# Keys and values of the linear attention computed in the edge loop instead of the node loop

## The diff under test

Keys, values, their squares, variances, scales and the product into `dots` leave the node loop. In the edge loop, one tile in 16 chunks, each step stands at a chunk of its own: keys (TensorE, chunk 3), copy and square (ScalarE, 8 and 10), values (TensorE, 12), copy and square (ScalarE, 17 and 18), variances (VectorE, 19), square root (ScalarE, 27), reciprocal, scale and scaled values (VectorE, 28 to 30), product (TensorE, 32). Keys and values share one PSUM bank and have two SBUF buffers each. `mixP` is made near the end of the edge loop (from chunk 818), and the mixing product, which was added to x in the edge loop, is made in the token stage and added there by VectorE, one row block of 128 nodes at a time. The edge loop still adds the bias `bout` to x and stores it. The ring of gathered chunks shrinks from 72 to 64. In the node loop, the PSUM banks of the transposes and of the table are doubled, the table of a tile is made one tile later, and the sort's steps are spread evenly over the 50 tiles.

```diff
-RING = 72
+RING = 64
...
             return (i - 12) // 4 if 12 <= i <= 12 + 4 * NE and i % 4 == 0 else None
+
+        def steps(i):
+
+            return range(i * len(STATES) // NT, (i + 1) * len(STATES) // NT)
...
-            def invert(i):
-                v.wait_ge(kstd_ready, i + 1)
-                v.reciprocal(kvr[:, :], kstd[:, :]).then_inc(kvr_ready, 1)
-
-            def scale_values(i):
-                k = i % 2
-                v.wait_ge(kvr_ready, i + 1)
-                v.tensor_tensor(scl[:, :], kvr[:, 0:MH], kvr[:, MH:2 * MH], ALU.mult).then_inc(scl_ready, 1)
-                v.wait_ge(scl_ready, i + 1)
-                if i >= 2:
-                    v.wait_ge(dt_done, i - 1)
-                v.tensor_tensor(vs[:, k, :].rearrange("p (h f) -> p h f", f=MF),
-                                vc[:, k, :].rearrange("p (h f) -> p h f", f=MF),
-                                bc(scl[:, :].unsqueeze(2), [TP, MH, MF]), ALU.mult).then_inc(vs_ready, 1)
...
-            def variances(i):
-                v.wait_ge(kv_copied, 4 * i + 4)
-                v.tensor_reduce(var[:, :], sq[:, i % 2, :].rearrange("p (h f) -> p h f", f=MF), axis=AX.X, op=ALU.add).then_inc(var_ready, 1)
...
             for i in range(NT):
-                sort_step(SLOTS * i)
+                todo = list(steps(i))
+                for n in todo[0:1]:
+                    sort_step(n)
                 if i + 1 < NT:
                     moments(i + 1)
-                if i >= 2:
-                    invert(i - 2)
+                for n in todo[1:2]:
+                    sort_step(n)
                 if i + 1 < NT:
                     aggregate(i + 1)
-                sort_step(SLOTS * i + 1)
-                if i >= 2:
-                    scale_values(i - 2)
                 deviation(i)
-                sort_step(SLOTS * i + 2)
+                for n in todo[2:3]:
+                    sort_step(n)
                 normalise(i)
-                sort_step(SLOTS * i + 3)
-                if i >= 1:
-                    variances(i - 1)
-            invert(NT - 2)
-            scale_values(NT - 2)
-            variances(NT - 1)
-            invert(NT - 1)
-            scale_values(NT - 1)
+                for n in todo[3:]:
+                    sort_step(n)
 
         @block.tensor
         def _(pe):
-            for q in range(4):
-                pe.matmul(DB[:, q * 128:(q + 1) * 128], g.zero[:, :], g.zero[:, :], start=True, stop=True)
 
             def sort_turn(n):
 
...
@@ -606,19 +556,17 @@
                 pe.matmul(BB[0:1, 0:n], g.ones[0:1, 0:1], row, start=False, stop=True).then_inc(bias_done, 1)
 
             for i in range(NT):
+                todo = list(steps(i))
+                if i >= 1:
+                    table(i - 1)
                 if expert_at(i) is not None:
                     bias(expert_at(i))
-                for a in range(3):
-                    sort_turn(SLOTS * i + a)
+                for n in todo[0:3]:
+                    sort_turn(n)
                 turn(i)
-                if i >= 2:
-                    product(i - 2)
-                table(i)
-                sort_turn(SLOTS * i + 3)
-                keys(i)
-                values(i)
-            product(NT - 2)
-            product(NT - 1)
+                for n in todo[3:]:
+                    sort_turn(n)
+            table(NT - 1)
...
+                todo = list(steps(i))
+                for n in todo[0:3]:
+                    sort_turn(n)
                 if i + 1 < NT:
                     deviation(i + 1)
+                features(i)
+                for n in todo[3:]:
+                    sort_turn(n)
                 if i >= 1:
-                    heads(i - 1)
-                keep(0, i)
-                keep(1, i)
+                    rows(i - 1)
                 if expert_at(i) is not None:
                     bias(expert_at(i))
-            heads(NT - 1)
+            rows(NT - 1)
...
@@ -873,17 +812,7 @@
             v.wait_ge(table, 5)
             v.tensor_copy(lrow, lowi).then_inc(lrow_ready, 1)
 
-            v.memset(dT[:, :, :], 0.0).then_inc(dz_ready, 1)
-            v.wait_ge(dz_ready, 1)
-            for h in range(2):
-                r = slice(64 * h, 64 * h + 64)
-                v.tensor_copy(dT[r, :, r], DB[r, :].rearrange("p (q c) -> p q c", q=4)[:, :, r]).then_inc(dt_ready, 1)
-            for q in range(2):
-                v.wait_ge(a_done, q + 1)
-                v.tensor_copy(mixA[:, 2 * q:2 * q + 2, :], (KB, TR)[q][:, :].rearrange("p (q c) -> p q c", q=2)).then_inc(a_ready, 1)
-            v.wait_ge(p_done, 1)
-            v.tensor_scalar(mixP[:, :, :], HB[:, :].rearrange("p (q c) -> p q c", q=2), 1.0 / N, None, ALU.mult).then_inc(p_ready, 1)
-
+            v.wait_ge(bout_in, 16)
...
@@ -942,9 +871,45 @@
                                 bc(w[:, m % 2, :].rearrange("p (h c) -> p h c", h=GH)[:, :, i].unsqueeze(2), [128, GH, HW]), ALU.mult).then_inc(wide_ready, 1)
 
             def base(u):
-                v.wait_ge(mixed_ready, u + 1)
                 v.wait_ge(xi_in[u % 6], 16 * (u // 6 + 1))
-                v.tensor_tensor(xi[:, u % 6, :], xi[:, u % 6, :], MB[u % 2][0:TP, 0:D], ALU.add).then_inc(base_made, 1)
+                v.tensor_tensor(xi[:, u % 6, :], xi[:, u % 6, :], boutbc[:, :], ALU.add).then_inc(base_made, 1)
+
+            def attention(u, n):
+
+                o = u - 1
+                if n == 6 and u < NT:
+                    base(u)
+                elif n == 3 and 0 <= o < NT:
+                    v.wait_ge(sq_ready, 2 * o + 2)
+                    v.tensor_reduce(var[:, :], sq[:, :].rearrange("p (h f) -> p h f", f=MF), axis=AX.X, op=ALU.add).then_inc(var_ready, 1)
+                elif n == 12 and 0 <= o < NT:
+                    v.wait_ge(kstd_ready, o + 1)
+                    v.reciprocal(kvr[:, :], kstd[:, :]).then_inc(kvr_ready, 1)
+                elif n == 13 and 0 <= o < NT:
+                    v.wait_ge(kvr_ready, o + 1)
+                    v.tensor_tensor(scl[:, :], kvr[:, 0:MH], kvr[:, MH:2 * MH], ALU.mult).then_inc(scl_ready, 1)
+                elif n == 14 and 0 <= o < NT:
+                    v.wait_ge(scl_ready, o + 1)
+                    v.wait_ge(v_copied, o + 1)
+                    vh = vc[:, o % 2, :].rearrange("p (h f) -> p h f", f=MF)
+                    v.tensor_tensor(vh, vh, bc(scl[:, :].unsqueeze(2), [TP, MH, MF]), ALU.mult).then_inc(vs_ready, 1)
+
+            def mix(c):
+                if c == MIX:
+                    v.memset(dT[:, :, :], 0.0).then_inc(dz_ready, 1)
+                elif c == MIX + 1:
+                    v.wait_ge(dz_ready, 1)
+                    v.wait_ge(dt_done, NT)
+                    for h in range(2):
+                        r = slice(64 * h, 64 * h + 64)
+                        v.tensor_copy(dT[r, :, r], DB[r, :].rearrange("p (q c) -> p q c", q=4)[:, :, r]).then_inc(dt_ready, 1)
+                elif c == MIX + 4:
+                    for q in range(2):
+                        v.wait_ge(a_done, q + 1)
+                        v.tensor_copy(mixA[:, 2 * q:2 * q + 2, :], (KB, TR)[q][:, :].rearrange("p (q c) -> p q c", q=2)).then_inc(a_ready, 1)
+                elif c == MIX + 8:
+                    v.wait_ge(p_done, 1)
+                    v.tensor_scalar(g.mixP[:, :, :], HB[:, :].rearrange("p (q c) -> p q c", q=2), 1.0 / N, None, ALU.mult)
 
             def left_scores(m):
                 v.wait_ge(hl_ready, 8 * m + 8)
...
-                        base(c // 16)
+                    if m >= 0:
+                        attention(c // 16, c % 16)
+                        mix(c)
             for c in range(NCH - LAG, NCH):
...
@@ -1067,29 +1033,48 @@
         @block.tensor
         def _(pe):
 
-            pe.wait_ge(dt_ready, 2)
             for q in range(4):
-                m = pe.matmul((KB, TR)[q // 2][:, (q % 2) * D:(q % 2 + 1) * D], dT[:, q, :], g.woT[:, q, :], start=True, stop=True)
-                if q % 2:
-                    m.then_inc(a_done, 1)
-            pe.wait_ge(a_ready, 2)
-            for k in range(2):
-                for q in range(4):
-                    m = pe.matmul(HB[:, k * D:(k + 1) * D], g.wq[:, q, k * 128:(k + 1) * 128], mixA[:, q, :],
-                                  start=(q == 0), stop=(q == 3))
-            m.then_inc(p_done, 1)
-            pe.wait_ge(p_ready, 1)
-            pe.wait_ge(bout_in, 16)
+                pe.matmul(DB[:, q * 128:(q + 1) * 128], g.zero[:, :], g.zero[:, :], start=True, stop=True)
             pe.wait_ge(split, 7)
             pe.wait_ge(bucket_in, 16)
 
-            def mixed(u):
-                pe.wait_ge(xt_in[u % 4], 16 * (u // 4 + 1))
-                if u >= 2:
-                    pe.wait_ge(base_made, u - 1)
-                for q in range(2):
-                    pe.matmul(MB[u % 2][0:TP, 0:D], xt[:, u % 4, q, :], mixP[:, q, :], start=(q == 0), stop=False)
```

(153 more changed lines are left out.)

19 lines of the change are left out of this document (4 added, 15 removed).

## What the kernel has to compute

```python
N, D, EDGES = 6250, 256, 100000        # nodes, features, edges
xn = layernorm(x)                      # [N, 256]

# graph attention, 4 heads of 64: softmax over the edges of each source node
h = (xn @ W).reshape(N, 4, 64)
e = leaky_relu((a_l * h).sum(-1)[src] + (a_r * h).sum(-1)[dst], 0.2)
gnn = segment_sum(segment_softmax(e, src)[:, :, None] * h[dst], src).reshape(N, 256)

# linear attention over all nodes, 8 heads of 64
q, k, v = split(xn @ Wqkv.T, 3)        # each [N, 512], split in heads
k, v = inst_norm(k), inst_norm(v)      # over the 64 of a head: mean 0, variance 1
dots = einsum('hnd,hne->hde', k, v)    # a sum over all nodes
mix = (einsum('hnd,hde->hne', q, dots) / N).reshape(N, 512) @ Wout.T + bout

x = x + gnn + mix
x = x + moe(layernorm(x))              # 8 experts 256 -> 512 -> 256, the top 2 for each node
```

## Baseline

| | |
|---|---|
| median of 3 runs | 2400.6 us (2391.14 to 2420.08) |
| profiled execution | 2420.88 us, span 2419.3 us |
| busy over the span | TensorE 1748.7, VectorE 1516.3, GpSimd 1123.9, ScalarE 1019.2 us |
| node loop | about 60 to 507 us |
| edge loop, gathers issued | 509.3 to 1603.5 us, 832 of them |
| tile of the node loop once the sort has ended | 6.03 us (variance reductions at 471.57, 478.00, 484.02, 490.05 us) |
| other VectorE operations of keys and values in a tile | reciprocal 0.25, product of scales 0.17, scaling 0.69 us |
| mixing product and its bias, one tile, edge loop | 1.03 and 0.69 us on TensorE |
| VectorE in the token stage, 1680 to 1800 us | 81.05 us busy of 120 |

### Its profile

The page is one execution under the profiler, slowest core; times in us unless marked ns, Lnnn a source line. Parts: engine busy times, 40 slices in busy tenths (PEclk is TensorE's granted clock), DMA queues, the critical chain, the costliest instruction groups (busy, mean ns, idle before and its releaser), DMA issues. The chain is left out here.

```text
span 2419.3 us, 39558 instructions
## 1 busy us (share of the span) xinstructions
PE 1748.7 (72%) x7440; PEld 1144.6 (47%) x7441; DVE 1516.3 (63%) x4199; ACT 1019.2 (42%) x3486; POOL 1123.9 (46%) x1165
## 2 busy tenths in 40 slices
PE   5688777945788687777778777775451699999950
PEld 4344444523455454454545454453441466666640
DVE  6997677654666666767666665766662355555534
ACT  0344444512555565655656565554440122222210
POOL 0000000047777777777777777740377233333330
PEclk9899889976666877877877777877555899999985
DMA  2311112144555555555555555471632222222228
GB/s 62 126 52 53 58 48 61 55 129 142 150 146 149 151 155 151 148 152 148 157 151 157 151 152 145 139 85 36 218 124 103 99 66 62 65 66 61 66 75 278
DMA packets 177334, 277.70 MB, mean 115 GB/s; under 512 B 44902, under 2 KB 127998, under 8 KB 176915
## 3 DMA queue, kind: packets, MB, share of 16 engines
q0 software_dynamic: 55584, 147.22, 22.5%
q1 hardware_dynamic: 108824, 113.91, 15.5%
q10 hardware_dynamic: 12764, 14.79, 1.8%
HBM read 216.34 MB, written 59.47 MB: 114 GB/s over the span
## 5 line engine op out<-in xcount | busy, mean ns | idle before, releaser
L854 POOL DMA_INDIRECT all_store<-table_d,edges_colidx x832 | 837.6, 1007 | 765.6 <-DVE edges_colidx L862 508.0
L1185 ACT ACTIVATE edge_spare<-all_store,edge_w 128x65 f32<-128x65 f32 x2496 | 627.4, 336 | 280.1 <-PE bank L1140 277.4
L1140 PE MATMUL bank<-edge_spare 128*128 128x260 f32 x1664 | 633.5, 516 | 10.5 <-DVE edge_spare L925 7.9
L1028 DVE TENSOR_TENSOR mix_acc<-mix_acc,bank 128x260 f32 x832 | 349.8, 420 | 300.6 <-PE bank L1140 217.1
L1140 PEld LDWEIGHTS bank<-edge_spare 128*128 128x128 f32 x1664 | 370.1, 248 | 95.1 <-ACT edge_spare L1185 24.0
L1566 POOL DMA_INDIRECT ys_d<-expert_y,expert_goali x106 | 106.1, 1001 | 277.6 <-DVE expert_y L1680 266.2
L1594 PE MATMUL bank<-all_store,expert_xsT 128*128 x424 | 203.3, 602 | 2.3 <-ACT expert_xsT L1633 1.1
L1608 PE MATMUL bank<-all_store,expert_hT 128*128 x848 | 200.7, 379 | 1.2 <-DVE expert_hT L1665 1.2
L1103 PE MATMUL bank<-edge_hl,edge_spare 128*128 x832 | 109.5, 182 | 124.4 <-issue 123.4
L1660 DVE TENSOR_TENSOR expert_hb<-bank,expert_b1bc 128x512 f32<-128x512 f32 x106 | 73.3, 691 | 193.9 <-issue 105.4
L1103 PEld LDWEIGHTS bank<-edge_hl,edge_spare 128*128 128x128 bf16 x832 | 79.3, 99 | 225.5 <-issue 205.6
(11 more groups left out here) (278 smaller groups left out, 2360.3 us busy)
## 6 DMA issues: line engine op xcount, KB each, us to landing
expert_xs<-xs_d SPq DMA_DIRECT2D x106, 128.0 KB
all_store<-table_d,edges_colidx POOLq DMA_INDIRECT x832
edges_sort<-lrow_d SPq DMA_DIRECT2D x26, 512.0 KB, 4.2
edge_lbc<-lrow_d SPq DMA_DIRECT2D x26, 512.0 KB, 4.4
table_d<-node_tab SPq DMA_DIRECT2D x50, 128.9 KB
token_tbase<-base_d SPq DMA_DIRECT2D x7, 896.0 KB
node_xin<-in_x SPq DMA_DIRECT2D x50, 125.0 KB
xnt_d<-node_xT SPq DMA_DIRECT2D x50, 125.0 KB, 2.5
```

The costliest lines, as they stand in the source:

```text
L854: pool.indirect_dma_start(gat[:, c % RING, :], None, g.table_d, bass.IndirectOffsetOnAxis(ap=g.colidx[:, c:c + 1], axis=0)).then_inc(gathe ...
L1028: v.tensor_tensor(a, a, AB[c % 4][:, 0:TW], ALU.add).then_inc(acc_done, 1)
L1140: pe.matmul(AB[c % 4][:, 0:TW], oh[:, (c // 4) % 2, c % 4, :], rhs[:, c % 6, :], start=True, stop=True).then_inc(agg_done, 1)
L1185: ins = act.activation(rhs[:, c % 6, h * HW:(h + 1) * HW], gat[:, c % RING, h * HW:(h + 1) * HW], ACT.Copy, scale=w[:, m % 2, j:j + 1])
```

## A guess before measuring

VectorE was taken to bound the node loop, and the gathers' consumer, with TensorE work on the path, the edge loop. The sum was 2400 - 140 (node loop) + 85 (edge loop) + 20 (token stage) = 2365 us, range 2285 to 2480.

## On the chip

The edit saved 4.1% of the run time.

| | before | after |
|---|---|---|
| median | 2404.66 us (4 runs) | 2307.64 us (4 runs) |
| ratio | | 0.9586, 95% interval 0.9552 to 0.962 |
| profiled execution, span | 2419.3 us | 2306.1 us |
| start of the edge loop (its first VectorE operation) | 507.1 us | 378.3 us |
| edge loop, to the first operation of the token stage | 1178.3 us | 1185.3 us |

So 128.9 us went out of the time before the edge loop, the edge loop took 7.0 us more although all the moved work now stands in it, and the token stage 8.7 us more. These are profiled executions; their difference of 113 us is wider than the 97 us of the medians because the profiled execution of before was one of its slower ones.

The account below looks back on a forecast made before the run.

Parts of the forecast that it names:

- The node loop, forecast 140 us less: Node loop, paced by VectorE: 117 us of VectorE work leaves, about 305 us remain instead of 447.
- The edge loop, forecast 85 us more: Edge loop: added TensorE work, 3.2 us a tile or 160 us for 50 tiles, lands about half.
- the two reliefs: Edge loop: some added TensorE work falls into waits for the scans, and the granted clock, 0.78, may rise; half taken.
- The reading that the consumer, not GpSimd alone, sets the pace: Edge loop: 82 gathers waited until a product of gathered rows freed a ring slot, so new TensorE work lands.
- The token stage, forecast 20 us more: Token stage: 49 added VectorE additions of about 0.4 us on its busiest engine, plus 20 us.
- The forecast's way to the other side: Edge loop: clock stays, all 160 us land, ScalarE's switching adds 50: about 2490 us; chance of slower 0.23.

## Looking back

### Why the prediction was right in direction and too small in size

The change made the kernel 4.1% faster, 97 us (2404.66 to 2307.64 us), where 35 us had been forecast (2365 us, in a range of 2285 to 2480 us).

**The main cause.** The node loop lost about 129 us of work and waiting, and the edge loop, which took the work over, became only 7 us longer. The moved keys, values and product are 289.6 us of TensorE time there, and the mixing product with its bias, which left it, had been 113.9 us. But TensorE, for which VectorE's additions alone waited 143 us of 980 in the loop, ran at a higher granted clock once it had more to do, so its other matmuls became shorter. The runs that show this apart from everything else had GpSimd's gathers halved, so that these limit nothing. With the moved matmuls cut to 8 columns the loop's clock was 0.71 and a sum of gathered rows took 556 ns; with the full matmuls it was 0.88 and 446 ns. 218 us of matmul went in, 164 us came back from the 1664 sums, and the time from first to last gather grew by 23 us.

**The node loop, forecast 140 us less: right but for 11 us.** The edge loop began 128.9 us earlier (507.1 to 378.3 us). Two places held the saving back. VectorE's waits for the sort's turns were 63.0 us instead of 50.5, with TensorE at a clock of 0.59 instead of 0.89 in this stage; and after VectorE's last operation, which ended at 367.2 us, the last table tile and its stores run alone until 378.3 us, where the stage before ended 2.3 us after VectorE.

**The edge loop, forecast 85 us more: this step failed.** The forecast took 160 us of added TensorE work, let half of it land (half is 80 us; it put down 85) and named waits and the clock as the two reliefs. It measured 7 us over the whole stage and 18 us in the gathers' issue. The work itself was not oversized: 289.6 us came and 113.9 us went, 176 us net. What was mis-sized is the relief, above all that by the clock. TensorE's busy time in the loop grew by 44 us only (855 to 899 us), so about 130 us came back, 91.8 us of it from the sums of gathered rows, as the clock rose from 0.76 to 0.86 in the middle of the loop; 37 us went into time in which TensorE had been idle (323 to 286 us); 7 us landed. The forecast should have priced every TensorE instruction of the loop at the new clock, not only the added ones.

**The reading that the consumer, not GpSimd alone, sets the pace: off by some 20 us, from a row that does not show it.** The 82 gathers that were said to wait for a ring slot waited 29.3 us, 0.36 us each, and the other 749 had a gap of 0.305 us with no wait at all; only two were over 1.4 us. That row shows GpSimd's ordinary gap. GpSimd in fact issued almost without a break: 837.6 us of gathers and 257.6 us of gaps are the whole 1094.2 us, and 860.2 us and 253.2 us are the whole 1112.5 us of the kernel after. So its issue is the longer limit in both kernels, and the 18 us are its own, 22.6 us of longer gathers less 4.4 us of gaps. The consumer is close beneath: with half the gathers left out, the issue took 1074 us before the change instead of 1094, and 1087 us after it instead of 1112. When the moved work was left out with all gathers issued, ScalarE waited 177 us for gathers and the kernel gained only 14 us (2293.22 us); with half the gathers the same cut gained 60 us (2291.95 to 2232.05 us). GpSimd thus hides some 45 us of what the moved work costs the consumer: without that work the consumer's own issue takes 1035 us and GpSimd's 1102.

**What the consumer's own pace is made of,** with half the gathers and over the whole loop: 1113 us without the moved work, 31 us more for its ScalarE and VectorE steps and small matmuls, 27 us more for the full matmuls, 1171 us in all; before, with the mixing product in the loop, 1167 us. (The time from first to last gather is no fair measure between the two kernels: with a ring of 64 in place of 72 the last gather waits for eight chunks more.) Taking the mixing product out, together with the smaller ring and the other placements, is worth the 54 us between 1167 and 1113, and it pays for most of the 58 us. No run takes these three apart.

**The relief is used up.** With keys and values computed twice, TensorE had 195 us more to do, the clock of the loop went from 0.86 to 0.88 only, and 147 us landed (2454.33 us). At a high clock the added matmuls cost three quarters of their time.

**The token stage, forecast 20 us more: half.** It took 8.7 us longer, 206.8 to 215.5 us. The 49 additions are there, 18.1 us, and the waits for the mixing product before them 21.6 us; that the rest of these fell into time in which VectorE had been idle before is likely, but no run shows it.

**The forecast's way to the other side** (it added up to 2490 us, above its own range) had table switching on ScalarE delay the softmax weights by 2 us a batch. That delay did not come. Each batch loads the exponential's and the square root's tables once, 1.28 us each, but the load for the weights stands in time that ScalarE waits anyway. The order of time on ScalarE in the kernel after:

```profile
1004.19 1.28 ACT L1155 ACT_TABLE_LOAD   x1
1008.61 0.31 ACT L1155 ACTIVATE edge_w<-edge_spare 128x128 f32<-128x128 f32 x1 [3.14 <-DVE edge_spare L971]
```

The load ends at 1005.47 us, and the exponential's input comes 3.1 us later; it waited for VectorE in this way in all 23 batches between 470 and 1450 us, 73.5 us together. The load for the square root stands in ScalarE's running time, and the square root follows it at once; what it costs is within the 31 us above.

### What to carry to other kernels

Where TensorE idles in short waits and its granted clock stands well below 1, price added matmul work by what the clock gives back to all the other matmuls of the stage, as long as the clock still rises; in this loop it stopped at 0.88, and from there three quarters of the added work landed. To see which engine sets the pace of a loop, take half of the suspect's work away, and compare its idle times with its ordinary gap between instructions: a small idle time with a releaser's name can be no more than that. Before moving work into a loop, look for a second limit just under the first one, since it decides what taking work out again would bring.

### What the runs showed of the hardware

The two levels of TensorE's clock show inside one batch. Four stretches of 3 us in the kernel before, then two in the kernel after:

```profile
1021.00:1024.00 3.00, 1.88 (x11) 1.26 (x11) 1.78 (x6) 2.90 (x13) 2.25 (x3) 1.00 0.44 139
...
1027.00:1030.00 3.00, 3.00 (x11) 2.09 (x11) 2.02 (x5) 1.25 (x5) 2.21 (x3) 0.50 0.35 97
1030.00:1033.00 3.00, 3.00 (x11) 1.81 (x10) 1.66 (x4) 2.58 (x11) 2.39 (x3) 0.50 0.44 114
1033.00:1036.00 3.00, 2.32 (x9) 1.59 (x8) 2.21 (x5) 2.12 (x11) 2.39 (x3) 0.68 0.89 276
```

```profile
1011.00:1014.00 3.00, 2.79 (x16) 2.24 (x16) 2.26 (x7) 2.43 (x10) 2.39 (x3) 1.00 0.65 180
1014.00:1017.00 3.00, 2.41 (x10) 1.48 (x11) 2.63 (x5) 3.00 (x13) 2.22 (x3) 1.00 0.54 146
```

At 1.2 GHz (0.50) TensorE is busy all of the 3 us. Four sums of gathered rows in the first of these stretches of the kernel before, at 2.4 GHz (1.00), and four in the second, at 1.2 GHz:

```profile
1021.93 1.12 PE L1140 MATMUL bank<-edge_spare 128*128 128x260 f32 x4
...
1028.89 2.07 PE L1140 MATMUL bank<-edge_spare 128*128 128x260 f32 x4
```

Over the whole loop, 919 of the 1664 sums ran at 1.00 in the kernel before (median 383 ns) and 663 at 0.50 (641 ns), the rest in between; in the kernel after 1334 and 287. A busy TensorE can thus be a slow one, and the busy time alone does not say how much work it has. The Trainium skill's page "TensorE: Matmul & The Clock Gate", section "What's actually happening", says of the throttled state that "activity releases the throttle"; the runs agree, as the loop's clock went from 0.71 to 0.88 with nothing but more and wider matmuls.

The gathers' own growth goes with VectorE's work. GpSimd was busy with them 837.6 us before, 849.3 us in the kernel after without the moved work, and 860.2 us in the kernel after. Gathers of over 1.15 us, against a median of 0.947, number 76, 94 and 125 (one of about 14 us in each run left out). The longest of them stand where VectorE runs two operations with both inputs in SBUF one behind the other, here the scaling of the values and the weighing of a chunk:

```profile
1091.04 0.67 DVE L895 TENSOR_TENSOR edge_vc<-edge_vc,edge_scl 125x512 f32<-125x512 f32 x1
...
1091.17 1.71 POOL L793 DMA_INDIRECT all_store<-table_d,edges_colidx  x1 [0.30 <-issue]
...
1091.64 0.41 DVE L870 TENSOR_TENSOR edge_spare<-all_store,edge_w 128x260 f32<-128x260 f32 x1
```

The Trainium skill's page "SBUF — State Buffer", section "Who interferes with whom", says that a VectorE instruction with two SBUF inputs contends with a GpSimd instruction that reads SBUF. The trace fits it, as a gather takes its indices from SBUF: 1.71 us instead of 0.95 for a gather beside 1.01 us of such VectorE work. That the two share a port is the page's account; no run here removed the VectorE operations alone.
